# A five-stage kernel: constants of its second stage loaded during the first, a 0/1 matrix built in another way, and one store moved ahead of another

### Which function is being tuned?

```python
# x: (4, 512, 256); ctx_1024: (4, 1024, 256); every stage adds to x through a tanh gate
x = x + tanh(g_xattn[0]) * align(ctx_1024, layernorm(x))     # DTW cost table, way back, expanded[j] += ctx[i]
x = x + tanh(g_ffn[0])   * block(layernorm(x))               # LN, QKV, rope, causal attention, proj, top-2 experts
x = x + tanh(g_xattn[1]) * cross_attention(layernorm(x), ctx_1024, ctx_1024, mask)
x = x + tanh(g_ffn[1])   * fp4_ffn(layernorm(x))
```

### Which lines change?

The constants of self-attention (`wqkv`, `rope`, `tri_q`, `tri_k`, `wproj`, gate weights and routing tables) are now views into buffers that live from the start to cross-attention (`mask_q`, `wq`, `wo` of `CrossFirst`), with `tri` and `ones` beside them. `AfterSelf.load` issues their 14 loads in `backtrack`, after the value stores and ahead of the reload of the context, and `backtrack` ends only when they are in. The two blocks ahead of `attend` are gone: the row of ones is loaded within `attend` behind the first rows, and the pads are set in VectorE's stream. To make room, several scratch tiles of the DTW stages share buffers. The 0/1 tile is a clamp of j to [first, last], compared with j for equality. `ffn.store` comes ahead of the last expert's rows.

```diff
@@ backtrack
-        wkv = sb("kv_w", [P, 2, DH, D], F32)
+        wkv = after.wkv
...
-        hit = sb("hop_hit", [P, SLOTS], F16)
+        hit = keep
-        seen = sb("row_seen", [P, SLOTS], F16)
-        best = sb("row_best", [P, SLOTS], F16)
+        seen, best = keep, cap[:, 0:SLOTS]
-        below = [sb(f"below{i}", [P, S], F16) for i in range(2)]
+        below = [keep[:, 0:S], cap[:, 0:S]]
...
+                after.load(sp, after_in)
                 sp.wait_ge(posed, RB)
                 sp.wait_ge(capping, RB)
                 sp.dma_start(ctx, d["ctx_1024"].rearrange("b (t p) d -> p (b t) d", p=P)).then_inc(ctx_in, 16)
...
+                sp.wait_ge(after_in, 16 * 14)
...
-                    nc.vector.tensor_scalar(below[n % 2][:, :], slots[:, 0:S], ends[:, 1, n:n + 1], None,
-                                            ALU.is_le).then_inc(cut, 1)
+                    nc.vector.tensor_scalar(below[n % 2][:, :], slots[:, 0:S], ends[:, 1, n:n + 1], ends[:, 0, n:n + 1],
+                                            ALU.min, ALU.max).then_inc(cut, 1)
                     dve.wait_ge(cut, n + 1)
-                    nc.vector.scalar_tensor_tensor(on[n % 3][:, :], slots[:, 0:S], ends[:, 0, n:n + 1],
-                                                   below[n % 2][:, :], ALU.is_ge, ALU.mult).then_inc(lit, 1)
+                    nc.vector.tensor_tensor(on[n % 3][:, :], slots[:, 0:S], below[n % 2][:, :],
+                                            ALU.is_equal).then_inc(lit, 1)
@@ SelfHeads
+    def wait_ready(self, pe, g):
+        super().wait_ready(pe, g)
+        if g == 0:
+            pe.wait_ge(self.ones_came, 16)
...
             if b == 1:
+                sp.dma_start(self.kT[STK:STK + MAXR, :, :].rearrange("p h s -> p (h s)"),
+                             self.ones3[:, 0:NH * self.keys].bitcast(BF16)).then_inc(self.ones_came, 16)
                 sp.wait_ge(self.zeroed, 1)
...
+        if at == -2 * self.units:
+            self.nc.vector.memset(self.vt[:, :, :, HD:HD + 1], 1.0)
+            self.nc.vector.memset(self.vt[:, :, :, HD + 1:VW], 0.0)
@@ AfterSelf
+        c = ahead.mask_q[:, :, :].rearrange("p t k -> p (t k)").bitcast(F32)
+        e = ahead.wo[:, :, :].rearrange("p h n -> p (h n)")
+        n = 3 * DH * D
+        self.wqkv = c[:, 0:n].rearrange("p (h n) -> p h n", h=DH)
...
+        self.wkv = c[:, 0:2 * DH * D].rearrange("p (i h n) -> p i h n", i=2, h=DH)
+        self.wproj = ahead.wq
...
@@ self_attention
-        with nc.Block() as block:
-            @block.sync
-            def _(sp):
-                sp.dma_start(wqkv[:], d["L0_ffn_Wqkv"].rearrange("(h p) n -> p h n", p=P)).then_inc(got, 16)
-                after.load(sp, got)
...
-                sp.wait_ge(got, 16 * 14)
...
@@ experts
+                    if i == NEXP - 1:
+                        ffn.store(sp)
                     sp.wait_ge(summed, (i + 1) * ST)
                     sp.dma_start(ys[i * CAP:(i + 1) * CAP, :].rearrange("(t p) k -> p t k", p=P),
                                  yr[:, i % 2, :, :]).then_inc(stored[i % 2], 16)
...
-                ffn.store(sp)
```

More of the change, by code:

```diff
@@ L161, in tanh_gate, with dtw_block @@
     return gate
-def dtw_block(nc, d, x_sb, y_sb, ident, identb, ctxT, keys_d, values_d, hT_d):
+def dtw_block(nc, d, x_sb, y_sb, ident, identb, ctxT, keys_d, values_d, hT_d, after):
     dist = nc.dram_tensor("dist", [P, ROW], F32).ap()
@@ L180, in dtw_block, with norm_inputs @@
                 with ExitStack() as es3:
-                    norm_inputs(nc, es3, d, x_sb, xn, ctxT, which, rows_i, norms, norms_d, spread)
+                    norm_inputs(nc, es3, d, x_sb, y_sb, xn, ctxT, which, rows_i, norms, norms_d, spread)
                 transpose_tokens(nc, es2, xn, lambda g, h: xnT[:, h, g * 512:(g + 1) * 512], ident, "xT", mul=-2.0)
-            dtw_costs(nc, d, dist, near, above, xnT, ctxT, which, norms, spread, x_sb)
-        backtrack(nc, d, near, above, spans, x_sb, y_sb, ident, identb, ctxT, keys_d, values_d, hT_d)
-def norm_inputs(nc, es, d, x_sb, xn, ctxT, which, rows_i, norms, norms_d, spread):
+            dtw_costs(nc, d, dist, near, above, xnT, ctxT, which, norms, spread, x_sb, y_sb)
+        backtrack(nc, d, near, above, spans, x_sb, y_sb, ident, identb, ctxT, keys_d, values_d, hT_d, after)
+def norm_inputs(nc, es, d, x_sb, y_sb, xn, ctxT, which, rows_i, norms, norms_d, spread):
     stats = es.enter_context(nc.sbuf_tensor("ln0_stats", [P, NT, 6], F32))
@@ L198, in norm_inputs @@
     rstd = es.enter_context(nc.sbuf_tensor("ln0_rstd", [P, NT], F32))
-    sq = es.enter_context(nc.sbuf_tensor("ctx_sq", [P, 4, SK], F32))
+    sq = y_sb[:, :, :].rearrange("p t d -> p (t d)").rearrange("p (n k) -> p n k", k=SK)
     ps = [es.enter_context(nc.psum_tensor(f"ps_n{i}", [P, 512], F32)) for i in range(2)]
@@ L261, in _, with dtw_costs @@
                 nc.scalar.copy(rows_i[:, LEAD + c * 512:LEAD + (c + 1) * 512], ps[c][0:B, :]).then_inc(kept, 1)
-def dtw_costs(nc, d, dist, near, above, xnT, ctxT, which, norms, spread, x_sb):
+def dtw_costs(nc, d, dist, near, above, xnT, ctxT, which, norms, spread, x_sb, y_sb):
     with ExitStack() as es:
@@ L291, in dtw_costs @@
         seeded, blank, wrapped = sem("seeded"), sem("blank"), sem("wrapped")
-        plain = x_sb[:, :, :].rearrange("p t d -> p (t d)")
-        stage = [ap_of(plain, 0, [plain.ap[0], [RB, WIDE], [1, RB]]), sb("stage", [P, WIDE, RB], F32)[:, :, :]]
+        plain = [t[:, :, :].rearrange("p t d -> p (t d)") for t in (x_sb, y_sb)]
+        stage = [ap_of(t, 0, [t.ap[0], [RB, WIDE], [1, RB]]) for t in plain]
         rows_j, share = sb("rows_j", [B, S], F32), sb("share", [B, P], F32)
@@ L547, in _, with backtrack @@
                 keep(1, NCH * CH)
-def backtrack(nc, d, near, above, spans, x_sb, y_sb, ident, identb, ctxT, keys_d, values_d, hT_d):
+def backtrack(nc, d, near, above, spans, x_sb, y_sb, ident, identb, ctxT, keys_d, values_d, hT_d, after):
     with ExitStack() as es:
@@ L615, in backtrack @@
         spilled = [sem(f"ln_spilled{i}") for i in range(2)]
-        vecs_in = sem("ln_vecs_in")
+        vecs_in, after_in = sem("ln_vecs_in"), sem("after_in")
         kv_in, padded, negated = sem("kv_in"), sem("kv_padded"), sem("kv_negated")
@@ L1044, in __init__ @@
         self.rest = sb.sb("rest", [P, QT * HG, HD])
-        self.hTb = None if given_keys else sb.sb("hTb", [P, DH, S])
     def due(self, p, u):
@@ L1464, in attend @@
         nm.clear()
-def attend_all(nc, stage, heads, ident, identb, ones):
-    came = heads.sb.sem("ones_came")
-    with nc.Block() as block:
-        @block.sync
-        def _(sp):
[L1474 to L1484, removed]
 def project_out(nc, nm, ident, attn, w, add):
@@ L1547, with __init__ @@
     ROUTE = 27
-    def __init__(self, nc, es, hT_d, wqkv, rope, tri_q, tri_k, after):
+    def __init__(self, nc, es, hT_d, ones3, after):
         super().__init__(nc, es, "l0", S)
-        self.hT_d, self.wqkv, self.rope, self.tri_q, self.tri_k = hT_d, wqkv, rope, tri_q, tri_k
+        self.hT_d, self.ones3, self.hTb = hT_d, ones3, self.sb.sb("hTb", [P, DH, S])
+        self.wqkv, self.rope, self.tri_q, self.tri_k = after.wqkv, after.rope, after.tri_q, after.tri_k
         self.qr = self.sb.sb("qr", [P, 2, QT * HG, HD])
@@ L1569, in open @@
             nm.sem(n) for n in ("stated", "averaged", "varied", "rooted", "rowed")]
-        self.routed, self.lifted, self.zeroed, self.cleared = [
-            nm.sem(n) for n in ("routed", "lifted", "zeroed", "cleared")]
+        self.routed, self.lifted, self.zeroed, self.cleared, self.ones_came = [
+            nm.sem(n) for n in ("routed", "lifted", "zeroed", "cleared", "ones_came")]
     def behind(self, b):
@@ L1856, with __init__ @@
 class AfterSelf:
-    def __init__(self, nc, es, d, y_sb, ident, slots, gates, sent, weights, vecs, xs):
+    def __init__(self, nc, d, ahead, y_sb, ident, tri, ones):
         self.nc, self.d, self.y_sb, self.ident = nc, d, y_sb, ident
[L1861 to L1866, removed]
+        c = ahead.mask_q[:, :, :].rearrange("p t k -> p (t k)").bitcast(F32)
+        e = ahead.wo[:, :, :].rearrange("p h n -> p (h n)")
+        n = 3 * DH * D
+        self.wqkv = c[:, 0:n].rearrange("p (h n) -> p h n", h=DH)
+        self.rope = c[:, n:n + 2 * QT * HG * HD].rearrange("p (i t e) -> p i t e", i=2, e=HD)
+        self.wkv = c[:, 0:2 * DH * D].rearrange("p (i h n) -> p i h n", i=2, h=DH)
+        self.wproj = ahead.wq
+        self.tri_q = e[:, 0:256].bitcast(BF16)
+        self.tri_k = e[:, 256:256 + P // 2].bitcast(BF16)
+        n = 256 + P // 2
+        self.wg = e[:, n:n + DH * NEXP].rearrange("p (h e) -> p h e", h=DH)
+        n += DH * NEXP
+        self.rank = e[:, n:n + QT * NEXP].rearrange("p (t e) -> p t e", t=QT)
+        n += QT * NEXP
+        self.base = e[:, n:n + QT * NEXP].rearrange("p (t e) -> p t e", t=QT)
+        self.tri, self.ones = tri, ones
+        self.vecs = None
@@ L1868, in load @@
     def load(self, sp, got):
```

(43 more changed lines are left out.)

### What did one profiled run look like?

The page is one execution under the profiler, slowest core; times in us unless marked ns, Lnnn a source line. Parts: engine busy times, 40 slices in busy tenths (PEclk is TensorE's granted clock), DMA queues, the critical chain, the costliest instruction groups (busy, mean ns, idle before and its releaser), DMA issues. The chain is left out here.

```text
span 2204.1 us, 36396 instructions
## 1 busy us (share of the span) xinstructions
PE 1648.6 (75%) x11708; PEld 922.3 (42%) x11772; DVE 1519.5 (69%) x6575; ACT 952.3 (43%) x1836; POOL 163.7 (7%) x234
## 2 busy tenths in 40 slices
PE   5865600099573898888389996599999999994998
PEld 3543400035262555554256665233434333323565
DVE  5699999899783777886213410687787777734897
ACT  1444432254411565566122221166666666662332
POOL 3000000000031001112300001210200000000000
PEclk9966555599795899999689998599999999997999
DMA  3211110134204000000053423522323132001000
GB/s 118 78 55 56 65 64 27 31 124 185 75 22 174 11 11 1 20 11 21 23 178 120 138 69 99 115 53 53 64 48 68 25 68 41 9 1 40 4 16 19
DMA packets 92421, 132.25 MB, mean 60 GB/s; under 512 B 12104, under 2 KB 69634, under 8 KB 90846
## 3 DMA queue, kind: packets, MB, share of 16 engines
q1 hardware_dynamic: 84020, 109.79, 17.7%
q10 hardware_dynamic: 5168, 12.85, 1.6%
q0 software_dynamic: 3072, 7.53, 1.2%
HBM read 87.60 MB, written 43.40 MB: 59 GB/s over the span
## 5 line engine op out<-in xcount | busy, mean ns | idle before, releaser
L1447 ACT ACTIVATE xam_exp<-xam_s 128x512 f32<-128x512 f32 x512 | 300.2, 598 | 182.1 <-PE xam_s L1308 133.9
L1274 PE MATMUL xam_s<-xa_kT,xa_qT 96*128 96x512 bf16 x512 | 201.9, 396 | 30.4 <-DVE xam_max L1371 25.1
L1371 DVE CUSTOM_DVE_ANT_0 xam_junk<-xam_s,xa_mask_q 128x512 bf16<-128x512 f32 x256 | 170.3, 688 | 67.5 <-PE xam_s L1274 67.3
L1371 DVE CUSTOM_DVE_ANT_0 xam_junk<-xam_s,xf_mask_q 128x512 bf16<-128x512 f32 x256 | 169.5, 688 | 59.5 <-PE xam_s L1274 58.3
L1305 PE MATMUL xam_s<-xa_qT,xa_kT 99*128 99x512 bf16 x512 | 196.0, 383 | 10.6 <-ACT xam_exp L1447 10.3
L1308 PE MATMUL xam_s<-xa_mask_k,identb 128*128 128x512 bf16 x454 | 172.6, 380 | 0.0
L450 DVE TENSOR_TENSOR_SCAN cost<-m,cost,dist_chunk 128x33 f32<-128x33 f32 x576 | 163.9, 285 | 0.1
L1371 DVE CUSTOM_DVE_ANT_0 l0m_junk<-l0m_s,l_tri_q 128x128 bf16<-128x128 f32 (+3 forms) x256 | 121.8, 486 | 60.1 <-PE l0m_s L1274 58.0
L368 PE MATMUL ps_d<-xnT,ctxT 128*32 128x112 f32 (+4 forms) x3168 | 102.0, 299 | 76.0 <-ACT x_sb L518 39.4
L1447 ACT ACTIVATE l0m_exp<-l0m_s 128x512 f32<-128x512 f32 (+3 forms) x256 | 105.9, 439 | 79.6 <-PE l0m_s L1308 77.8
L926 PE MATMUL ps_e<-near,start_terms 128*128 128x512 f16 x66 | 19.7, 299 | 160.9 <-DMA lag<-c_lag 160.9
(11 more groups left out here) (341 smaller groups left out, 3464.6 us busy)
## 6 DMA issues: line engine op xcount, KB each, us to landing
exw_w<-L_ffn_W SPq DMA_DIRECT2D x16, 1024.0 KB, 7.6
xa_kT<-keys_d SPq DMA_DIRECT2D x96, 128.0 KB, 4.7
dist_chunk<-dist SPq DMA_DIRECT2D x36, 264.0 KB
values_d<-kv_values SPq DMA_DIRECT2D x16, 512.0 KB, 2.7
xf_mask<-mask_BxSxS_ik SPq DMA_DIRECT2D x8, 1024.0 KB, 8.6
xa_vt<-values_d SPq DMA_DIRECT2D x16, 512.0 KB, 6.6
keys_d<-kv_keys SPq DMA_DIRECT2D x16, 384.0 KB, 2.5
x_sb<-x SPq DMA_DIRECT2D x2, 2048.0 KB, 11.1
```

Of the source, the lines that this page charges most:

```text
L1274: nc.tensor.matmul(ps1[n % 2][:, 0:w], qT[0:STK, slot(g, h), qt * P:(qt + 1) * P], kT[0:STK, slot(g, h), f * 512:f * 512 + w], start=True, ...
L1371: nc.vector.tensor_tensor_reduce(junk[:, n % NJ, 0:w], ps1[n % 2][:, 0:w], heads.bias_q(g, qt, f), 1.0, NEG * 4, ALU.add, ALU.max, mx[:, g ...
L1447: nc.scalar.activation(ebuf[at % NE][:, q0:512], ps2[at % 2][:, q0:512], ACT.Exp).then_inc(exped, 1)
```

### What were the times without the change?

| | |
|---|---|
| time, median of 3 runs | 2210.26 us (2201.91 to 2211.8) |
| profiled execution | 2205.85 us, span 2204.1 us |
| granted TensorE clock, mean | 0.868 of full speed |
| busy PE / DVE / ACT / POOL | 75% / 69% / 43% / 7% |
| SyncE waiting for the last FFN store in `experts` (line 1965) | 5.1 us |

### What was predicted before the run?

The prediction took three serial places, where engines meet and most stand still, to be nearly all on the path that sets the end; 12.5 + 6 + 4 - 1 = 21.5 us less gave about 2188 us, within 2178 to 2199 us.

### Did it help?

Run time went down by 0.78%.

The changed kernel takes 2192.9 us (median of 5 runs, 2186.12 to 2195.38) against 2205.55 us for the kernel before in the same comparison (2201.91 to 2211.8). The ratio is 0.9922 with a 95% interval of 0.9902 to 0.9941: about 17 us less, between 13 and 22 us.

A forecast was written before the change was run, and what follows sets the result against it.

The forecast's parts named there:

- the two setup blocks ahead of self-attention: Start of self-attention: with both blocks gone, the first projection's row load takes the first setup load's place, about 12.5 us less.
- The FFN stores: End of the experts: stores go earlier, under the last expert's matmuls, leaving only the rows' own store; 3 to 5, say 4 us less.
- The 0/1 tiles: Tile loop: operation falls from 751 to about 410 ns, freeing some 11 us of VectorE; 6 us counted.
- the clamp costs as much as the comparison: Tile loop on VectorE: the clamp should cost as much as the comparison that it replaces.
- The context's reload: Before the context's split: 14 loads ahead, some 6 us of issuing plus traffic, partly hidden behind VectorE's walk; 1 us lost.
- The way to a slower kernel that was named: Attention: lower granted TensorE clock, one more 55 us slice at half speed costs some 27 us, about 2216 us; slower 0.02.

The follow-up runs named there:

- second comparison: Kernel before and changed kernel run and traced once more, both unchanged, on one chip; ratio 0.9907 (0.9874 to 0.9939).

### Why was the prediction right, and where its terms were off?

The forecast was 2188 us, 21.5 us less, within 2178 to 2199 us. Two comparisons gave ratios of 0.9922 and 0.9907, that is about 17 and 20 us less, and the first median was 2192.9 us. The total came out well partly by luck. With 3.1 us for the new tiles in place of 6, 5.6 us for the stores in place of 4 and nothing lost by the reload, the same sum is 21.3 us: one term too high and two too low.

**Main cause: the two setup blocks ahead of self-attention (forecast 12.5 us, measured 12.6 us).** From the last store of the normalised rows to their reload, 16.6 us passed before the change and 4.0 us after it. With the two blocks alone put back, this stretch took 16.3 us and the kernel lost 10.8 us of its gain (ratio 0.9971 to the kernel before, against 0.9922; against the second comparison's 0.9907 it is 14.1 us). But for two pads that VectorE set in 1.0 us, only the DMA queue had work in these blocks. The forecast read this rightly from two starts on the timeline: what waits behind a block of loads moves up by the time between its first issue and the next stage's first.

**The FFN stores (forecast 4 us, measured 5.6 us).** From the issue of the last expert rows' store to cross-attention's first load, 11.0 us became 5.4 us. With the stores alone put back it was 10.9 us again. The mechanism held; the size was low, because 4 us less would have left 7 us for the rows' own store and the meeting of the engines. It took 5.4 us, in 2.5 us of which SyncE waited for the store. The rest of the old wait was the issue and the landing of the FFN stores.

**The 0/1 tiles (forecast 6 us, measured 5.0 us, of which 3.1 us are the new form).** The step that failed is the term's size: it counted most of the 7.5 us that TensorE idled for VectorE as time to be won. Only 2.9 us of it went; the other 4.6 us stayed, though the tile's two operations together take a quarter less. In the even part of the loop TensorE sets the pace in both kernels, as VectorE's timeline shows (start us, us, operation, and in brackets its idle time and for whom). Before:

```profile
608.21 0.35 DVE L791 TENSOR_SCALAR below<-slots,ends 128x512 f16<-128x512 f16 x1 [0.17 <-PE ps_e L975]
...
609.52 0.35 DVE L791 TENSOR_SCALAR below<-slots,ends 128x512 f16<-128x512 f16 x1 [0.17 <-PE ps_e L975]
```

And after:

```profile
608.93 0.41 DVE L792 TENSOR_SCALAR way_cap<-slots,ends 128x512 f16<-128x512 f16 x1 [0.44 <-PE ps_e L976]
...
610.24 0.41 DVE L792 TENSOR_SCALAR way_keep<-slots,ends 128x512 f16<-128x512 f16 x1 [0.44 <-PE ps_e L976]
```

A tile comes every 1.31 us in both; the faster operations only lengthen VectorE's own wait from 0.17 to 0.44 us. The form pays only in the places where VectorE also adds and normalises a batch: there the step from one tile to the next fell by about 0.5 us six times, for instance from 3.1 to 2.6 us. The loop took 52.6 us in all four traces with the new form and 55.7 us in both with the old form in the new buffers. The forecast that the clamp costs as much as the comparison was wrong too (405 to 411 ns against 348 ns), in the even part of the loop at no cost. That the comparison for equality, a plain two-tensor operation on 16 bits, takes 425 ns where the three-operand form takes 751 ns is in line with the Trainium skill, page "VectorE: DVE Perf Modes", section "The perf-mode tier table": it gives tensor_tensor a mode of double rate for bf16 data in SBUF (here the inputs are fp16 and the result is bf16). It has no row for the three-operand form.

The other 1.9 to 2.7 us of this loop, between the kernel before (57.6 and 58.4 us) and the old form in the new buffers (55.7 us), have two parts. The first goes with the clock at the loop's start. The rows show stretch, length, PE busy with its matmuls, granted clock, DMA share and GB/s. The kernel before, second trace, whose first matmul of the loop starts at 604.6 us:

```profile
605.00:607.00 2.00, 2.00 (x11) 0.50 0.00 0
607.00:609.00 2.00, 2.00 (x11) 0.50 0.00 0
609.00:611.00 2.00, 2.00 (x13) 0.60 0.03 8
611.00:613.00 2.00, 2.00 (x21) 1.00 0.00 0
```

The kernel with only the new homes, whose first matmul starts at 603.3 us:

```profile
604.00:606.00 2.00, 2.00 (x11) 0.50 0.00 0
606.00:608.00 2.00, 2.00 (x17) 0.79 0.00 0
608.00:610.00 2.00, 2.00 (x21) 1.00 0.03 8
```

In the first the matmuls stay at 1.2 GHz (0.50) for about 6.0 us of the loop, in the second for about 3.5 us. The fifth tile's first matmul comes 8.1 us after the loop's first in both traces of the kernel before, and 7.0 and 7.1 us after it with the old form in the new buffers: 1.1 us. The Trainium skill, page "TensorE: Matmul & The Clock Gate", section "Part 1: The HAM clock gate", says that the monitor which releases the clock runs freely and does not start with the work, so that the same kernel sees the rise at different places from run to run. Within one kernel the rise in this loop moved little here (5.9 and 6.0 us after the first matmul in the kernel before), so these traces do not show that this is the cause. Why all six traces with the new homes rise 3.4 to 3.9 us after the first matmul and both traces of the kernel before later is not settled; two traces are few.

The second part lies in the loop's two turns in the middle, where TensorE waits for the normalised rows of a batch. The kernel before, second trace, and the kernel with only the new homes, at the first of them:

```profile
632.82 1.10 PE L964 MATMUL ps_e<-ident,kv_keys 128*128 128x128 f32 x8 [1.85 <-ACT kv_keys L869]
629.57 1.09 PE L963 MATMUL ps_e<-ident,kv_keys 128*128 128x128 f32 x8 [1.10 <-ACT kv_keys L868]
```

Over both turns the waits sum to 2.85 and 3.61 us in the two traces of the kernel before and to 2.1 us in both traces of the old form in the new buffers, so 0.7 and 1.5 us more before. Why the rows came later there was not tried.

**The context's reload (forecast 1 us lost, measured 0).** It was issued at 557.5 us instead of 547.9 us, and the last split of the context began at 598.9 us instead of 590.8 us; 3.4 us of both are only the later end of VectorE's walk. The other 6.2 us of the reload's delay agree with the forecast's "some 6 us of issuing". The spans' way through memory behind VectorE's walk lasts longer: the first tile came 7.3 us after the walk's end in the changed kernel, 7.2 us before the change and 7.4 us with the loads moved back. TensorE's wait for the row ends, behind its last matmul of the split, fell from 7.1 to 2.4 us. That is what was left of the slack; that more loads in this place would show is likely but was not tried.

**What the forecast did not count.** The local gains add up to 23.2 us, and the first two profiled spans differ by 13.0 us. The missing 10 us lie in stages with unchanged work, and stages with the same code move by several us between traces: 41.4 and 44.7 us for the same first stretch, 316.2 to 322.3 us for the same attention, 68.4 and 70.6 us from cross-attention's first load to its first scores in the kernel before. The spans of the second pair of traces, on one chip, differ by 24.8 us, with an execution of the kernel before that was slower than its seven timed ones. With all three pieces undone and only the new buffer homes left, the kernel took 1.0015 times the kernel before (1.0001 to 1.0029). So the homes probably cost something, up to 6 us. As the tile loop of that kernel was 1.9 to 2.7 us shorter than in the kernel before, some 5 us may be lost elsewhere, by estimate from these numbers; no stretch of the traces shows where. The way to a slower kernel that was named, a slice of attention at half clock (27 us), occurred only in small: over the scores the first trace of the changed kernel had a mean granted clock of 0.92 against 0.94 in the first trace of the kernel before, and took 3.3 us longer.

### What carries over to other kernels?

A block that only loads constants between two stages costs its issues, the landing and a meeting of all engines, here 12 us for two blocks, while every busy share stays the same; look for stretches of the timeline in which only the DMA queue acts, and give their targets a home that is free earlier. When an engine feeds another in a loop, read who waits in the even part: 8.5 us saved on the feeder gave 3.1 us, because TensorE set the pace of each tile. Compare traces by stretches, and trace the same code twice before a difference in an untouched stage is explained.

### What did the runs show of the hardware that was not expected?

A TENSOR_SCALAR with two scalars from memory (minimum, then maximum) on 128x512 fp16 took 404 to 411 ns, with one scalar and one comparison 346 to 349 ns, into the same buffers. Whether the second scalar or the second operation costs the difference was not tried.

The first stretch of the kernel, with the same instructions, took 41.4 us with a granted clock of 1.00 in the first 7 us of the squares' product and 44.7 us with 0.59.
